# One core, a fused transformer chain: the subtraction ahead of the softmax moved from VectorE to GpSimd, sine and cosine of a step evaluated in one activation, and more identity products on TensorE at the end of each layernorm

## The diff under test

`idle` takes a count: four identity products before each of the last two spreads of a layernorm (before: ahead of the last but one alone), and eight instead of four at its end. `shift`, the subtraction of the maximum, is a new function that GpSimd runs; it was the end of `scores` on VectorE. The first Gelu stands ahead of the first exponentials. The two additions of the projection's bias to untouched columns move from the start of VectorE's work in the projection to just before its last two additions. In the trigonometric stage the indices of sine and cosine share one tile, and one activation evaluates both, in all steps but the first and the last; the values lie in two buffers of double size instead of three, some setup tiles reuse weights that are no longer needed, and VectorE instead of GpSimd makes the first two of the four final additions.

```diff
@@ -349,9 +349,9 @@
                         mm = pe.matmul(rstd_ps[k][:, 0:N], core.first_row[rows, :], std[u][rows, :], start=True, stop=True)
                     mm.then_inc(spread_made, 1)
-                def idle():
+                def idle(times):
                     pe.wait_ge(std_made, unit0 + UNITS)
-                    for _ in range(IDLE):
+                    for _ in range(times):
                         pe.matmul(var_ps[:, N:N + P], core.w["ident"][:], core.w["ident"][:], start=True, stop=True)
                 for u in range(UNITS + 2):
@@ -361,11 +361,11 @@
                         variances(u - 1)
                     if u < UNITS:
                         means(u, range(2, PAIRS))
-                    if u == UNITS:
-                        idle()
+                    if u >= UNITS:
+                        idle(IDLE)
                     if u >= 2:
                         spread(u - 2)
-                idle()
+                idle(2 * IDLE)
             @block.gpsimd
             def _(pool):
@@ -1042,17 +1042,22 @@
         pool.tensor_tensor(self.scaled[n % self.WIDE][:].rearrange("p (h d) -> p h d", d=self.HD), self.mixed[s][:],
                            self.inv[s][:].unsqueeze(2).broadcast_to([P, self.HEADS, self.HD]), ALU.mult).then_inc(self.scaled_made, 1)
+    def shift(self, pool, n):
+        s = n % self.SLOTS
+        pool.wait_ge(self.top_made, n + 1)
+        if n >= self.WIDE:
+            pool.wait_ge(self.weight_made, n - self.WIDE + 1)
+        pool.tensor_tensor(self.shifted[n % self.WIDE][:], self.score[s][:], self.top[s][:].unsqueeze(2).broadcast_to([P, self.HEADS, self.HEADS]),
+                           ALU.subtract).then_inc(self.shifted_made, 1)
+
     def scores(self, ve, n):
         s = n % self.SLOTS
         ve.wait_ge(self.prod_made, n + 1)
+        if n >= self.SLOTS:
+            ve.wait_ge(self.shifted_made, n - 2)
         ve.tensor_reduce(self.score[s][:], self.prod[s][:], AX.X, ALU.add).then_inc(self.score_made, 1)
         ve.wait_ge(self.score_made, n + 1)
         ve.tensor_reduce(self.top[s][:], self.score[s][:], AX.X, ALU.max).then_inc(self.top_made, 1)
-        ve.wait_ge(self.top_made, n + 1)
-        if n >= self.WIDE:
-            ve.wait_ge(self.weight_made, n - self.WIDE + 1)
-        ve.tensor_tensor(self.shifted[n % self.WIDE][:], self.score[s][:], self.top[s][:].unsqueeze(2).broadcast_to([P, self.HEADS, self.HEADS]),
-                         ALU.subtract).then_inc(self.shifted_made, 1)
     def mix(self, ve, n):
         s = n % self.SLOTS
@@ -1165,12 +1170,13 @@
                 for n in range(5):
                     leave_qk(n)
+                gelus(0)
                 for n in range(OF):
                     mixing.exponentials(act, n)
                 for g in range(GROUPS):
                     steps = steps_of(g)
-                    gelus(steps[0])
                     if g:
+                        gelus(steps[0])
                         mixing.leave_turned(act, g - 1)
                     leave_qk(OF * g + 5)
                     leave_qk(OF * g + 6)
@@ -1186,9 +1192,13 @@
             def _(pool):
                 for n in range(4):
                     mixing.products(pool, n)
+                    if n:
+                        mixing.shift(pool, n - 1)
                 for n in range(LAST):
                     if n + 4 < LAST:
                         mixing.products(pool, n + 4)
+                    if n + 3 < LAST:
+                        mixing.shift(pool, n + 3)
                     mixing.scale(pool, n)
             @block.vector
@@ -1320,9 +1330,13 @@
             def _(pool):
                 for n in range(4):
                     mixing.products(pool, OF * GROUPS[0] + n)
+                    if n:
+                        mixing.shift(pool, OF * GROUPS[0] + n - 1)
                 for n in range(OF * GROUPS[0], LAST):
                     if n + 4 < LAST:
                         mixing.products(pool, n + 4)
+                    if n + 3 < LAST:
+                        mixing.shift(pool, n + 3)
                     mixing.scale(pool, n)
             @block.vector
@@ -1348,9 +1362,6 @@
                 ve.wait_ge(parity_made, 1)
                 for par in range(2):
                     ve.tensor_scalar(w_par[par][:], W["wp_w"][:], parity[:, par:par + 1], None, ALU.mult).then_inc(w_made, 1)
-                for first, n in ((WINDOW * 2 + PAST, HEADS - PAST), (WINDOW * 2 + HEADS + PAST, SEQ - (WINDOW * 2 + HEADS + PAST))):
-                    at = (first + SHIFT) % SEQ
-                    ve.tensor_scalar(res[:, :, at:at + n], res[:, :, at:at + n], W["wp_b"][:, 0:1], None, ALU.add)
                 for j in range(OF):
                     mixing.scores(ve, OF * GROUPS[0] + j)
                 for i, g in enumerate(GROUPS):
@@ -1360,11 +1371,15 @@
                         mixing.mix(ve, OF * g + j)
                         if j < 2:
                             add(2 * i + j)
+                for first, n in ((WINDOW * 2 + PAST, HEADS - PAST), (WINDOW * 2 + HEADS + PAST, SEQ - (WINDOW * 2 + HEADS + PAST))):
+                    at = (first + SHIFT) % SEQ
+                    ve.tensor_scalar(res[:, :, at:at + n], res[:, :, at:at + n], W["wp_b"][:, 0:1], None, ALU.add)
                 add(6)
                 add(7)
 def trig_ffn(nc, core, dram, pieces):
+
@@ -1385,13 +1400,11 @@
         sb = lambda name, shape, dt=F32: ctx.enter_context(nc.sbuf_tensor(f"f1_{name}", shape, dt))
         ps = lambda name, shape: ctx.enter_context(nc.psum_tensor(f"f1_{name}_ps", shape, F32))
         sem = lambda name: core.keep(nc.semaphore(f"f1_{name}"))
-        scale = sb("scale", [P, NF])
-        shift = sb("shift", [P, NF])
-        absw = sb("absw", [P, NF])
+        scale, absw = (W["a0_wq"][:, n * NF:(n + 1) * NF] for n in range(2))
+        shift, shift_f = (W["a0_wk"][:, n * NF:(n + 1) * NF] for n in range(2))
         cols = sb("cols", [P, QUAD, R, 2, 32])
         proj = sb("proj", [P, QUAD, P])
         shift_i = sb("shift_i", [P, NF], I32)
-        shift_f = sb("shift_f", [P, NF])
         proj_in, set_up, angle_made, sin_at_made, cos_raw_made, cos_at_made, value_made, used = (
             sem(n) for n in ("proj_in", "set_up", "angle_made", "sin_at_made", "cos_raw_made", "cos_at_made", "value_made", "used"))
         sums_sb, y_made, y_sb, e_made = (sem(n) for n in ("sums_sb", "y_made", "y_sb", "e_made"))
@@ -1428,10 +1441,11 @@
         layernorm(nc, core, "f1_ln", pieces, ve_first=set_up_scales, pool_last=set_up_columns)
         angle = sb("angle", [P, 2, T], I16)
-        sin_at = [sb(f"sin_at{s}", [P, 2, T], I16) for s in range(2)]
-        cos_at = [sb(f"cos_at{s}", [P, 2, T], I16) for s in range(2)]
-        value = [sb(f"value{s}", [P, 2, T]) for s in range(3)]
-        sums = [[sb(f"sums{j}{q}", [P, N]) for q in range(BANKS)] for j in range(QUAD)]
+        used_up = W["wp_w"].rearrange("p h d -> p (h d)")
+        at = [sb(f"at{s}", [P, 4, T], I16) for s in range(2)]
+        value = [sb(f"value{s}", [P, 4, T]) for s in range(2)]
+        dead = [used_up[:, n * N:(n + 1) * N] for n in range(3)] + [W["a1_wqkv"][:, 0:N]]
+        sums = [[dead[BANKS * j + q] if j < 2 else sb(f"sums{j}{q}", [P, N]) for q in range(BANKS)] for j in range(QUAD)]
         sum_ps = [[ps(f"sum{s}{q}", [P, 512]) for q in range(BANKS)] for s in range(2)]
         y_ps = [ps(f"y{p}", [P, 512]) for p in range(GROUPS)]
         last_ps = [sum_ps[s][q] for s in range(2) for q in range(BANKS)]
@@ -1465,14 +1479,13 @@
                     if m % R == 0 and QUAD * c + j >= 2:
                         pe.wait_ge(sums_sb, BANKS * (QUAD * c + j - 1))
                     for cs in (1, 0):
-                        a = 2 * k + 1 - cs
-                        pe.wait_ge(value_made, a + 1)
+                        pe.wait_ge(value_made, 2 * k + 2 - cs)
                         for i in range(2):
                             r = (m + i) % R
                             for q in range(BANKS):
                                 for p in range(GROUPS):
                                     t0 = (GROUPS * q + p) * N
-                                    mm = pe.matmul(sum_ps[j % 2][q][32 * p:32 * (p + 1), 0:N], cols[:, j, r, cs], value[a % 3][:, i, t0:t0 + N],
+                                    mm = pe.matmul(sum_ps[j % 2][q][32 * p:32 * (p + 1), 0:N], cols[:, j, r, cs], value[k % 2][:, 2 * (1 - cs) + i, t0:t0 + N],
                                                    start=(r == 0 and cs == 1), stop=(r == R - 1 and cs == 0))
                         mm.then_inc(used, 1)
                     if c and k % STEPS in (1, 3):
@@ -1483,12 +1496,16 @@
             @block.scalar
             def _(act):
                 for k in range(ALL):
-                    for at, at_made, turn in ((sin_at, sin_at_made, 0), (cos_at, cos_at_made, 1)):
-                        a = 2 * k + turn
-                        act.wait_ge(at_made, k + 1)
-                        if a >= 3:
```

(26 more changed lines are left out.)

## The computation

```python
def _layernorm(x, axis=-1, eps=1e-05):
    m = jnp.mean(x, axis=axis, keepdims=True)
    v = jnp.var(x, axis=axis, keepdims=True)
    return (x - m) / jnp.sqrt(v + eps)

def _L1_attn_ref(x, w_qkv, w_proj, b_proj):      # H = 8 heads of 16, windows of W = 64 tokens
    ...
    attn = jnp.einsum('bwhd,bwgd->bwhg', q, k) * SCALE
    attn = jax.nn.softmax(attn, axis=-1)
    out = jnp.einsum('bwhg,bwgd->bwhd', attn, v)
    out = out.transpose(0, 2, 1, 3).reshape(B * nw, W, C)
    out = out @ w_proj.T + b_proj
    ...

def _L1_ffn_ref(x, W, B_param, attn_cos, attn_sin, proj_cos_w, proj_sin_w):
    ...
    wavelength = 1.0 + jnp.abs(W)
    theta = x[..., None, :] / wavelength + B_param
    sin_theta, cos_theta = _lookup_sin_cos(theta)      # tables of 1024 entries
    cos_sum = jnp.sum(cos_theta * attn_cos, axis=-1)
    sin_sum = jnp.sum(sin_theta * attn_sin, axis=-1)
    out = jnp.einsum('bsn,dn->bsd', cos_sum, proj_cos_w) + jnp.einsum('bsn,dn->bsd', sin_sum, proj_sin_w)
    return jax.nn.silu(out)

h = h + _L0_ffn_ref(_layernorm(h, axis=-1), ...)       # experts: gelu(x @ w1[e]) @ w2[e], routed
h = h + _L1_attn_ref(_layernorm(h, axis=-1), ...)
h = h + _L1_ffn_ref(_layernorm(h, axis=-1), ...)
```

## Where the time went without the edit

| quantity | value |
|---|---|
| time, median of three (lowest to highest) | 2100.33 us (2099.82 to 2107.07) |
| the profiled execution's own time, and its span | 2100.28 us, 2098.5 us |
| busy over the span: PE, DVE, ACT, POOL | 77%, 76%, 65%, 29% |
| experts and mixing | 338.4 to about 501 us |
| one-unit layernorm, then mixing and projection | 501.6 to about 587.5 us |
| layernorm, then trigonometric stage | 587.7 to about 1120.7 us |
| trigonometric stage, start of one activation to the start of the next | 3.86 us |

### Profiler output for the unedited kernel

The page is one execution under the profiler, slowest core; times in us unless marked ns, Lnnn a source line. Parts: engine busy times, 40 slices in busy tenths (PEclk is TensorE's granted clock), DMA queues, the critical chain, the costliest instruction groups (busy, mean ns, idle before and its releaser), DMA issues. The chain is left out here.

```text
span 2098.5 us, 42406 instructions
## 1 busy us (share of the span) xinstructions
PE 1613.0 (77%) x14988; PEld 1139.0 (54%) x14988; DVE 1589.3 (76%) x4070; ACT 1361.8 (65%) x3374; POOL 615.3 (29%) x914
## 2 busy tenths in 40 slices
PE   3799997997665555555557899877777899999996
PEld 1488884444542222222224565666666578888874
DVE  5656667998879888898884656899999546556556
ACT  1258873443049999999994212499999466666643
POOL 2135554443220000000002301276666323333322
PEclk8799998998779999999998989899999799999997
DMA  5000002000000000000000000000000000000001
GB/s 159 6 8 16 14 9 101 31 31 1 1 6 1 1 1 1 1 1 1 1 1 1 1 2 2 5 11 11 10 10 9 1 1 2 1 1 1 2 1 45
DMA packets 29012, 26.68 MB, mean 13 GB/s; under 512 B 11170, under 2 KB 23121, under 8 KB 28673
## 3 DMA queue, kind: packets, MB, share of 16 engines
q1 hardware_dynamic: 27360, 22.26, 3.6%
q0 software_dynamic: 864, 1.43, 0.3%
q10 hardware_dynamic: 576, 0.26, 0.0%
HBM read 16.96 MB, written 2.34 MB: 9 GB/s over the span
## 5 line engine op out<-in xcount | busy, mean ns | idle before, releaser
L1475 PE MATMUL f_sum_ps<-f_value,f_cols 128*32 128x282 f32 x4096 | 272.1, 407 | 224.3 <-ACT f_value L1491 224.3
L1475 PEld LDWEIGHTS f_sum_ps<-f_value,f_cols 128*32 128x32 f32 x4096 | 121.7, 110 | 374.2 <-ACT f_value L1491 277.1
L1491 ACT ACTIVATE f_value<-f_sin_at 128x4512 f32<-128x4512 int16 x64 | 252.8, 3950 | 3.0 <-DVE f_sin_at L1517 3.0
L1491 ACT ACTIVATE f_value<-f_cos_at 128x4512 f32<-128x4512 int16 x64 | 252.8, 3950 | 0.0
L1509 DVE TENSOR_SCALAR f_angle<-normed,f_scale,f_shift 128x2256 int16<-128x2256 f32 x128 | 180.1, 1449 | 1.0 <-PEq L319 1.0
L820 PE MATMUL f_s_ps<-f_k_all,f_qbd 128*128 128x141 f32 x576 | 97.1, 307 | 76.3 <-ACT f_prob L904 72.6
L2015 ACT ACTIVATE a_prob<-a_s_ps,a_negmax 128x141 f32<-128x141 f32 x288 | 105.3, 375 | 76.2 <-DVE a_negmax L2050 75.4
L1399 POOL TENSOR_TENSOR h<-h,normed 128x1128 f32<-128x1128 f32 x2 | 5.1, 2564 | 502.5 <-ACT normed L1495 502.5
L1893 POOL TENSOR_TENSOR a_prob<-a_prob,a_rinv 128x384 f32<-128x384 f32 x96 | 79.4, 828 | 246.8 <-DVE a_rinv L2062 246.8
L820 PEld LDWEIGHTS f_s_ps<-f_k_all,f_qbd 128*128 128x128 f32 x576 | 77.9, 197 | 98.6 <-ACT f_prob L904 62.7
L1517 DVE TENSOR_SCALAR f_sin_at<-f_angle 128x4512 int16<-128x4512 int16 x64 | 85.4, 1335 | 43.0 <-ACT f_value L1491 42.7
(11 more groups left out here) (389 smaller groups left out, 4499.6 us busy)
## 6 DMA issues: line engine op xcount, KB each, us to landing
m_w<-in_m_w SPq DMA_DIRECT2D x16, 256.0 KB, 2.9
m_share<-expert_share SPq DMA_DIRECT2D x8, 512.0 KB, 9.0
f_qbd<-f_q_all SPq DMA_DIRECT2D x256, 8.8 KB, 1.8
a_qbd<-a_q_all SPq DMA_DIRECT2D x128, 17.6 KB, 1.9
out_h<-h SPq DMA_DIRECT2D x4, 564.0 KB, 2.8
tok_x<-in_x SPq DMA_DIRECT2D x4, 512.0 KB, 13.1
h<-in_txt POOLq DMA_DIRECT2D x1, 1232.0 KB, 12.4
w_f_we<-in_f_we SPq DMA_DIRECT2D x1, 1024.0 KB
```

The costliest lines, as they stand in the source:

```text
L1475: mm = pe.matmul(sum_ps[j % 2][q][32 * p:32 * (p + 1), 0:N], cols[:, j, r, cs], value[a % 3][:, i, t0:t0 + N], start=(r == 0 and cs == 1), ...
L1491: act.activation(value[a % 3][:], at[k % 2][:], ACT.Sin, bias=-math.pi, scale=STEP).then_inc(value_made, 1)
```

## Measured

Change in run time: -1.0%.

The changed kernel took 2078.53 us in the median of four executions (2077.71 to 2081.53), the kernel before 2100.07 us beside it. The ratio is 0.990, with a 95% interval of 0.987 to 0.993. The profiled execution took 2077.88 us, with a span of 2076.1 us.

What follows compares the result with a forecast made beforehand. It took TensorE to bound the experts (-7.5 us), VectorE the projection (-3.5), ScalarE the trigonometric stage (-4), and TensorE's idling and clock to cost time at layernorm ends (-9): total -24 us, 2076 us, range 2063 to 2090.

Steps and rivals of the forecast that it cites:

- Beside the experts TensorE sets the pace: Expert stage: a group takes 18.14 us whatever VectorE does, so moving the subtraction buys nothing in steady groups.
- The Gelu first gives -5.7: Start of the experts: TensorE waited 6.30 us for a Gelu behind the first exponentials; Gelu first gives -5.7 us.
- the end -1.8: End of the expert stage, where VectorE drains last: -1.8 us.
- Projection -3.5 us: Projection, bound by VectorE: subtraction moved, part becoming waits for TensorE, and bias additions leaving the start, together -3.5 us.
- its one-unit layernorm +1: The layernorm with one unit: it pays +1 us for the added identity products.
- 62 merges -5.8: Trigonometric stage, ScalarE never idle: about 0.09 us lost per instruction, so 62 merged activations give -5.8 us.
- the second step +1.8: Trigonometric stage: the second step must wait for its cosine indices, +1.8 us.
- Products in the gap ahead of the last spread keep the clock: Layernorm ends, TensorE idle 1.41 us: products there should keep the clock, -1.0 us in each of seven layernorms.
- -3 us behind them: Stages behind the layernorms: about -3 us in all from the kept clock.
- The strongest way to a slower time: Merged steps' 3.4 us pauses halve the clock, +12 us; layernorm products outlast VectorE, +16 us; about 2112 us; slower: chance 0.03.
- the first two gains: Expert stage -7.5 us and projection -3.5 us, the first two sums of the prediction.

## Afterwards

### Why the prediction was right in its sum, and where its steps missed

The sum of -24 us for 2076 us stands against -21.5 us and 2078.5 us. That it came so near is in part luck, since two wrong sizes for the identity products nearly cancelled.

The main cause of the measured outcome has two parts. The first is work moved off the bounds of three stages: experts -4.5, projection -4.0 and trigonometric stage -3.2 us, 11.8 us together. For the first two, putting parts back confirmed it: with the subtraction back on VectorE the kernel took 2087.7 us, with the first exponentials ahead of the first Gelu 2082.5 us. The merged activations were not put back alone; their gain is read from the trace. The second part is TensorE's clock. Five stages with unchanged code of their own lost 11.95 us, and the identity products in the layernorms' tails let TensorE enter some of them at 2.4 instead of 1.2 GHz. Put on the kernel before by themselves, the four ahead of the last spread took it from 2101.6 to 2085.7 us. With all products of the changed kernel taken back, the dense attention (249.7 us) and the decay stage (167.3 us) returned to about their old lengths (248.9 and 167.6 us), so 7.3 of the 11.95 us are shown to be the products' work. The 3.4 us of the wide attention are not: without the products it took 391.8 us, against 395.4 us in the changed kernel and 398.7 us before.

- *Beside the experts TensorE sets the pace, so the subtraction taken off VectorE buys nothing in the steady groups.* Right: groups took 18.14 us with the subtraction on either engine. *The Gelu first gives -5.7, the end -1.8.* Too large: the start gave 4.2 us, the first group lost 0.3 and the end gave 0.6, 4.5 us in all. The first wait for a Gelu fell from 6.30 to 2.83 us and not to nothing, since the Gelu's table load (1.28 us) starts only after the last of five copies of queries and keys at 343.4 us, and 1.81 us went to a new wait for VectorE. The step also priced the two edits as if the Gelu's place alone did it. With the subtraction left on VectorE that new wait was 4.98 us, the clock fell in it, and the stage took 189.2 us; with the exponentials left first it took 187.1; only both together gave 182.9. Two edits that are each worth nothing alone in this stage gave 4.5 us together, because removing one bound uncovered the next.
- *Projection -3.5 us, its one-unit layernorm +1.* The projection gained more: 4.0 us together with its layernorm, which cost 0.3. The subtraction on GpSimd is 2.6 of it (84.7 us with it put back). The bias additions took 4.66 us on VectorE while GpSimd formed products, and 0.45 us at their new place, just ahead of a wait of 6 us for TensorE. Here an operation of 0.2 to 0.3 us that takes 1.55 or 2.33 us is one that stands waiting. The Trainium skill, page SBUF — State Buffer, section "SBUF: two separate sides", says that VectorE and GpSimd share a pair of ports as an exclusive lock held for the whole instruction, which a VectorE operation with two inputs in SBUF needs when GpSimd reads SBUF. The trace agrees: the subtraction took 0.22 us beside an idle GpSimd, and 1.55 us when a product of 2.34 us had begun 0.87 us before it, so that both ended within 0.1 us of each other.
- *Trigonometric stage: 62 merges -5.8, the second step +1.8.* Right to a tenth. The merged activations took 7.711 us, and 62 of them 472.15 us start to start, 7.615 us each, where two had taken 7.71: -5.8 us. The second step waited 1.82 us for its cosine indices. But 0.8 us were lost ahead of the first activation, in the layernorm (see the next step), so the stage with its layernorm gained 3.2 us. The Trainium skill, page ScalarE: Activation LUTs, section "What ACT_TABLE_LOAD costs", gives 186 ns plus 0.833 ns an element, and 93 ns of overlap between neighbours; the trace agrees (3950 ns for 4512 elements, 3860 ns apart).
- *Products in the gap ahead of the last spread keep the clock: -1.0 us in each of seven layernorms, and -3 us behind them.* This is the step that failed, though the two errors nearly cancel. The layernorms that can be measured whole (six of eight) changed by -0.96 to +0.80 us and by -0.3 us in sum. The step read a last spread of 2.28 us as the half-clock form of one of 0.76 us. But a last spread that starts while VectorE is still scaling takes 1.71 to 1.72 us at a granted clock of 1.00, since its products wait for the scalings one by one; full clock was worth 0.57 us there. In two of the eight layernorms of the kernel before, ahead of the decay stage and of the sparse attention, it took 1.71 and 1.72 us at a granted clock of 0.99 and 1.00 already. In the layernorm ahead of the trigonometric stage the clock fell even before the added products, and the spread before the last took 1.32 instead of 0.76 us. The eight products at the end ran on for 2.05 us, longer than VectorE's last scaling of 1.52 us. The gain came behind the border: the decay stage with its layernorm lost 4.6 us, of which the layernorm is 1.0, and the dense attention 2.7, of which the layernorm is 0.2. These two alone give 6.1 us behind the border, against the 3 us put down for all stages.
- *The strongest way to a slower time: the clock falls in the pauses of the merged steps, and the products outlast VectorE, 2112 us.* As written, with the first two gains alone, its terms add up to 2117 us. The clock did fall. It was 0.87 over the trigonometric stage instead of 0.98, and pauses of up to 3.6 us stood between the bursts. It cost nothing: at half clock four of the step's 64 products took 0.47 us, so all of them 7.5 us (an estimate from the first burst), which still fits into a step of 7.6 us. The real danger was one that the prediction did not name. With the products of the kernel before, the same changed kernel took over 2105 us in six of ten executions; with both groups of products and nothing else changed, seven of ten took over 2116 us, and a trace of one shows the decay stage at half clock for 81 us of unbroken work, 28.9 us longer than before. The changed kernel's four executions were free of it.

What stays open is why an execution falls into that long stretch. In the one slow trace that was taken the instructions and the lull of about 10 us ahead of it are as in the changed kernel, and the clock rises after the lull in both; in the slow one it falls again within 4 us. The Trainium skill, page TensorE: Matmul & The Clock Gate, warns in its section "Seeing it yourself" that the clock events of a trace can be unreliable and that the gate has been seen stuck at a low ratio (it says a quarter) for over 50 us. Here the ratio was a half and the stretch 81 us, and the work itself ran slow: a group of four identity products of the decay stage took 1.22 us in it and 0.71 us in the changed kernel. The number of products does not order the kernels: none of the executions of the kernel before (sixteen on one chip, fifteen on another) took over 2110 us, although its layernorms hold the fewest. Whether what counts is the moment at which the decay stage begins was not tried.

The eight products at the layernorm's end are no part of the gain. With four there, all else as changed, the kernel took 2071.6 us, 7 less (beside a kernel before of 2101.2 us there and 2100.1 here).

### What to carry to other kernels

Before pricing an edit that keeps an engine awake, look at the granted clock in the first microseconds of the next stage, since the gain is there. Read the clock of a long instruction group before calling it slow by the clock: it can be waiting inside, product by product. Place the filler in the gap ahead of the last dependent work and not behind it, where it delays the border (-16 us against +25 us here; the one execution of the latter that was traced was only 5 us slower). When one stage has two close bounds, price the edits together and look for the next wait that each uncovers. Time a kernel whose clock can fall in ten executions and not in three: one part of this change, taken alone, was a gain of 11 us or a loss of 17, depending on the execution.

### What the runs showed of the hardware that was not expected

TensorE stayed at half clock through 81 us in which it was busy without a break, in a program with one core at work, after it had been back at full clock for 3 us. At full clock it gets through 182 instructions of the same work in 10 us, against 98 to 118 there. The slow time came and went between executions of one kernel on one chip: 2089.6 to 2091.9 us or 2116.3 to 2127.4 us, with nothing between.
